# A third column picked by TensorE, and single rows fetched by SyncE, in a graph network with 400,000 edges

### What is the reference?

```python
# 12500 nodes, 400000 edges, float32
h = max(layernorm(x), 0)
msg = relu(h[src] + edge_attr @ Wl + bl)              # 400000 x 64
x = x + (h + segment_sum(msg, dst)) @ Wn + bn
h = max(layernorm(x), 0)
# twice, the second with its own weights:
hw = (z @ W.T).reshape(n, 4, 16)
alpha = leaky_relu(a_src[src] + a_dst[dst] + a_edge, 0.2)
ex = exp(alpha - segment_max(alpha, dst)[dst])
out = segment_sum(ex / segment_sum(ex, dst)[dst] * hw[src], dst) + b
```

### What was edited?

In the attention stages TensorE picks three columns of 25 and GpSimd gathers 22. The picked rows have 68 numbers: the score of a head takes the place of its column of ones, which VectorE writes back once the score is read. Picking, selecting and the next one-hot go column by column. In every fourth group of all three stages (31 of 125) one more column is not gathered: SyncE reads its 128 node numbers from SBUF, 32 at a time, and issues one transfer per row, a quarter of the rows in each group. Gathered rows have four buffers instead of two, GpSimd may run that far ahead, and ScalarE waits for an old store only before it overwrites its buffer.

```diff
-PICKS = 2
+PICKS = 3
 FEW = G - PICKS
+ROWS = P // AHEAD
+LOADS = 32
+QHALF = QUADS // 2
...
+def alone(q):
+    return q == 0
+
+def tiles_of(q, last, whole):
+    return whole if last or not alone(q) else whole - 1
...
+def fetch_rows(nc, m, sp, rows, column, table, lo, done):
+
+    for start in range(lo, lo + ROWS, LOADS):
+        _, nodes = nc.values_load_multi_w_load_instructions(
+            m.row_idx[0:1, start:start + LOADS], engines=[mybir.EngineType.SP], min_val=0, max_val=N - 1,
+            skip_runtime_bounds_check_because="they are numbers of nodes")
+        for e, node in enumerate(nodes):
+            sp.dma_start(rows[start + e:start + e + 1, column, :], table[bass.ds(node, 1), :]).then_inc(done, 16)
...
-    rows_g = [take(G, ROW) for _ in range(2)]
+    rows_g = [take(G, ROW)] + [m.area(q * G * ROW, G, ROW, of=m.stream) for q in range(AHEAD - 1)]
...
+            def load_row_idx(g):
+                sp.dma_start(m.row_idx[:, :], row_v[bass.ds(g * G + FEW - 1, 1), :], allow_slow_non_contiguous=True).then_inc(m.row_idx_in, 16)
...
+            def more_rows(q, i):
+                if alone(q):
+                    sp.wait_ge(m.row_idx_in, 16 * (i + 1 + (layer + 1) * QUADS))
+                    sp.sem_inc(m.turn, 1)
+                fetch_rows(nc, m, sp, rows_g[0], FEW - 1, m.att_table, q * ROWS, rows_in)
...
-            with sp.Fori(0, QUADS - 1) as i:
+            load_row_idx(0)
+            for q in range(AHEAD):
+                more_rows(q, 0)
+            load_row_idx(4)
+            with sp.Fori(0, QUADS - 2) as i:
                 for q in range(AHEAD):
                     more_idx(q, i)
                     more_inputs(q, i)
+                    more_rows(q, i + 1)
+                load_row_idx(4 * i + 8)
...
-                for t in range(FEW):
-                    pool.indirect_dma_start(rows_g[k][:, t, :], None, m.att_table,
-                                            bass.IndirectOffsetOnAxis(m.idx[:, q, t:t + 1], 0)).then_inc(gathered[k], 16)
+                for t in range(tiles_of(q, last, FEW)):
+                    pool.indirect_dma_start(rows_g[q][:, t, :], None, m.att_table,
+                                            bass.IndirectOffsetOnAxis(m.idx[:, q, t:t + 1], 0)).then_inc(gathered[q], 16)
...
+            def body(g, more=True):
+                pick(g, 0)
+                if more:
+                    spread_lane(g + 1)
+                for c in range(1, PICKS):
+                    pick(g, c)
...
             def body(q, g, i, ahead=2):
                 k, n = q % 2, 2 * i + q // 2
-                take_picked(k, g)
-                if ahead > 0:
-                    make_hot(g + 1)
+                for c in range(PICKS):
+                    take_picked(q, g, c)
+                    if ahead > 0:
+                        make_hot(g + 1, c)
...
-                dve.wait_ge(gathered[k], 16 * FEW * (n + 1))
-                nc.vector.tensor_tensor(raw, rows_g[k][:, :, ACC:ROW].rearrange("p g h -> p h g"), edge_term, ALU.add)
+                dve.wait_ge(gathered[q], 16 * (tiles_before(q, i, last, FEW) + tiles_earlier(q, layer)))
+                if alone(q) and not last:
+                    dve.wait_ge(rows_in, 16 * P * (i + 1))
+                by_edge = rows_g[q][:, 0:FEW, ACC:ROW].rearrange("p g h -> p h g")
+                by_pick = rows_g[q][:, FEW:G, 0:ACC].rearrange("p g (h c) -> p h g c", h=H)[:, :, :, C]
+                nc.vector.tensor_tensor(raw[:, :, 0:FEW], by_edge, edge_term[:, :, 0:FEW], ALU.add)
+                nc.vector.tensor_tensor(raw[:, :, FEW:G], by_pick, edge_term[:, :, FEW:G], ALU.add)
...
+                nc.vector.memset(by_pick, 1.0)
+                dve.drain()
```

More of the change, by code:

```diff
@@ L120, in __init__ @@
         self.idx_in = [ctx.enter_context(nc.semaphore(f"idx_in{q}")) for q in range(AHEAD)]
+        self.row_idx_in = ctx.enter_context(nc.semaphore("row_idx_in"))
+        self.gathered = [ctx.enter_context(nc.semaphore(f"gathered{q}")) for q in range(AHEAD)]
         self.turn = ctx.enter_context(nc.semaphore("turn"))
@@ L217, in area @@
         return v
[L220 to L225, removed]
 def idx_loads(q, passes):
@@ L237, in run_quads, with run_halves, tiles_before, tiles_in @@
             body(q, 4 * i + q, i)
-    body(0, 4 * QUADS, QUADS)
-def run_halves(eng, first, between, second, close=None):
-    for start, end, body in ((0, HALF, first), (HALF, PAIRS, second)):
+    body(0, 4 * QUADS, QUADS, last=True)
+def run_halves(eng, first, between, second):
+    for start, end, body in ((0, QHALF, first), (QHALF, QUADS, second)):
         with eng.Fori(start, end) as i:
[L245 to L248, removed]
+            for q in range(AHEAD):
+                body(q, 4 * i + q, i)
         if start == 0:
             between()
-    second(0, 2 * PAIRS, PAIRS)
+    second(0, 4 * QUADS, QUADS, last=True)
+def alone(q):
+    return q == 0
+def tiles_of(q, last, whole):
+    return whole if last or not alone(q) else whole - 1
+def tiles_before(q, i, last, whole):
+    return i * tiles_of(q, False, whole) + tiles_of(q, last, whole)
+def tiles_in(q, whole):
+    return QUADS * tiles_of(q, False, whole) + (whole if q == 0 else 0)
+def tiles_earlier(q, layer):
+    return tiles_in(q, G) + layer * tiles_in(q, FEW)
+def fetch_rows(nc, m, sp, rows, column, table, lo, done):
[5 more added lines that the diff above has]
+            sp.dma_start(rows[start + e:start + e + 1, column, :], table[bass.ds(node, 1), :]).then_inc(done, 16)
 def layer_norm(nc, dve, x, y, sq, stat, cols, std_wanted, std_ready, nth):
@@ L640, in message_edges @@
     attr_in = [sem(f"attr_in{k}") for k in range(2)]
-    gathered = [sem(f"gathered{k}") for k in range(2)]
+    gathered = m.gathered
+    rows_in = sem("rows_in")
     projected = sem("projected")
@@ L669, in message_edges @@
     attr = [m.area(k * G * P, G, P, parts=D + 1, of=m.stream) for k in range(2)]
[L670 to L675, removed]
+    rows_g = [m.area(q * G * D, G, D) for q in range(AHEAD)]
+    at = AHEAD * G * D
     keeps = m.area(at, D, W)
@@ L682, in message_edges @@
     rows_out = [m.area(at + k * G * D, G, D) for k in range(2)]
+    at += 2 * G * D
+    zeros = m.area(at, 500)
+    pick_src = m.area(at + 500, GROUPS, PICKS, dt=I32)
+    pick_place = m.area(at + 500 + GROUPS * PICKS, GROUPS, PICKS)
     SPLIT = ((0, 13), (13, G))
@@ L686, in message_edges @@
     BANK = 8
-    READY = 4
+    READY = 8
     lanes = m.psum[:, 3072:3072 + LO]
@@ L735, in more_attr @@
                     load_attr(q % 2, 4 * i + q + 2)
+                def more_rows(q, i):
+                    if alone(q):
+                        sp.wait_ge(m.row_idx_in, 16 * (i + 1))
+                        sp.sem_inc(m.turn, 1)
+                    fetch_rows(nc, m, sp, rows_g[0], G - 1, m.relu_table, q * ROWS, rows_in)
                 for k in range(2):
                     load_attr(k, k)
-                with sp.Fori(0, QUADS - 1) as i:
+                for q in range(AHEAD):
+                    more_rows(q, 0)
+                load_row_idx(4)
+                with sp.Fori(0, QUADS - 2) as i:
                     for q in range(AHEAD):
@@ L742, in stream @@
                         more_attr(q, i)
+                        more_rows(q, i + 1)
+                    load_row_idx(4 * i + 8)
+                for q in range(AHEAD):
+                    more_idx(q, QUADS - 2)
+                    more_attr(q, QUADS - 2)
+                    more_rows(q, QUADS - 1)
                 more_idx(0, QUADS - 1)
@@ L757, in _, with body @@
             nc.gpsimd.iota(m.node_ids[:, :], pattern=[[1, NJ]], base=E, channel_multiplier=NJ).then_inc(lanes_ready, 1)
-            def body(q, g, i):
-                k = q % 2
+            def body(q, g, i, last=False):
                 pool.wait_ge(m.idx_in[q], 16 * (i + 1))
-                pool.wait_ge(projected, READY + 2 * (4 * i + q) - 2)
+                pool.wait_ge(projected, 2 * (4 * i + q) + 2)
                 pool.sem_inc(m.turn, 1)
-                for t in range(G):
-                    pool.indirect_dma_start(rows_g[k][:, t, :], None, m.relu_table,
-                                            bass.IndirectOffsetOnAxis(m.idx[:, q, t:t + 1], 0)).then_inc(gathered[k], 16)
+                for t in range(tiles_of(q, last, G)):
+                    pool.indirect_dma_start(rows_g[q][:, t, :], None, m.relu_table,
+                                            bass.IndirectOffsetOnAxis(m.idx[:, q, t:t + 1], 0)).then_inc(gathered[q], 16)
             def between():
@@ L794, in _, with project @@
                 nc.tensor.matmul(ps_count, zero[:, 0:HI], zero[:, HI:HI + LO], start=(slot == 0), stop=False).then_inc(counted, 1)
-            def project(k, g, n):
-                pe.wait_ge(attr_in[k], 16 * (n + 1))
+            def project(q, g, i, last=False):
+                k = q % 2
+                pe.wait_ge(attr_in[k], 16 * (2 * i + q // 2 + 1))
                 for half, (lo, hi) in enumerate(SPLIT):
```

(118 more changed lines are left out.)

32 lines of the change are left out of this document (20 added, 12 removed).

### What does the profiler show before the change?

One profiled execution on the slowest core, in us unless ns is written; L12 is line 12 of the kernel. 1 busy time (PEld: TensorE's weight loads), 2 busy tenths in 40 slices (PEclk: granted clock), 3 DMA queues, 4 the chain that ended last, 5 costly groups with the idle time before them and its releaser, 6 DMA issues. The chain is left out here.

```text
span 12104.4 us, 101312 instructions
## 1 busy us (share of the span) xinstructions
PE 7451.0 (62%) x33423; PEld 4115.3 (34%) x33423; DVE 5995.9 (50%) x6201; ACT 2618.5 (22%) x2519; POOL 8961.9 (74%) x9383
## 2 busy tenths in 40 slices
PE   4555555444444467777777777735777777777772
PEld 3444444333333333333333333322333333333331
DVE  5555554111111256656565656534666566666664
ACT  1222221221222122222222222212222222222221
POOL 6777777777777767777777777767777777777775
PEclk7666666555555578888888888857888888888886
DMA  5333333333333122222222222212222222222222
GB/s 135 81 81 78 78 81 77 80 81 77 79 81 78 32 61 63 65 62 66 62 66 62 66 62 66 62 45 48 63 65 63 66 63 66 63 65 63 65 63 65
DMA packets 517923, 830.16 MB, mean 69 GB/s; under 512 B 306825, under 2 KB 311532, under 8 KB 508890
## 3 DMA queue, kind: packets, MB, share of 16 engines
q0 software_dynamic: 299968, 326.02, 15.1%
q10 hardware_dynamic: 75996, 339.90, 7.2%
q1 hardware_dynamic: 141918, 163.77, 6.0%
HBM read 471.99 MB, written 361.81 MB: 69 GB/s over the span
## 5 line engine op out<-in xcount | busy, mean ns | idle before, releaser
L1392 POOL DMA_INDIRECT work<-att_table,idx x5750 | 5461.8, 950 | 1796.1 <-issue 1752.7
L766 POOL DMA_INDIRECT work<-relu_table,idx x3125 | 2963.6, 948 | 961.4 <-issue 952.5
L808 PE MATMUL psum<-work,ident 128*128 128x512 f32 x1000 | 746.3, 902 | 1760.0 <-DMA work<-relu_table,idx 1760.0
L941 DVE TENSOR_TENSOR_SCAN work<-work,psum 128x1664 f32<-128x1664 f32 x125 | 452.6, 3621 | 2642.9 <-ACT psum L841 2642.9
L1411 PE MATMUL psum<-h_nodes,dst_hi 128*128 128x504 bf16 x6000 | 1746.8, 462 | 12.1 <-DVE dst_hi L1480 12.1
L1402 PE MATMUL psum<-ident,chunk_tmp 128*128 128x128 f32 x1000 | 305.5, 461 | 2102.7 <-DVE chunk_tmp L1475 2102.7
L1411 PE MATMUL psum<-h_nodes,dst_lo 128*128 128x504 bf16 x6000 | 1315.9, 376 | 0.0
L802 PE MATMUL psum<-w_edge,stream 65*128 65x64 f32 x6250 | 1054.0, 345 | 172.2 <-ACT psum L841 172.2
L802 PEld LDWEIGHTS psum<-w_edge,stream 65*128 65x128 f32 x6250 | 1015.0, 257 | 332.5 <-ACT psum L841 330.9
L1524 DVE TENSOR_TENSOR psum<-work,psum 128x1700 f32<-128x1700 f32 x250 | 810.2, 3241 | 480.0 <-ACT work L1436 480.0
L1411 PEld LDWEIGHTS psum<-h_nodes,dst_hi 128*128 128x128 bf16 x6000 | 715.4, 119 | 974.8 <-issue 555.3
(11 more groups left out here) (254 smaller groups left out, 7435.8 us busy)
## 6 DMA issues: line engine op xcount, KB each, us to landing
edge_rows<-work ACTq DMA_DIRECT2D x250, 900.0 KB, 3.7
stream<-in_edge_attr SPq DMA_DIRECT2D x125, 800.0 KB
edge_sums<-work ACTq DMA_DIRECT2D x125, 800.0 KB, 3.3
work<-att_table,idx POOLq DMA_INDIRECT x5750, 2.5
work<-relu_table,idx POOLq DMA_INDIRECT x3125
work<-adst_edges SPq DMA_DIRECT2D x250, 50.0 KB
work<-att_table SPq DMA_DIRECT2D x2, 3528.0 KB, 14.9
adst_edges<-work ACTq DMA_DIRECT2D x1, 6250.0 KB
```

Of the source, the lines that this page charges most:

```text
L766: pool.indirect_dma_start(rows_g[k][:, t, :], None, m.relu_table, bass.IndirectOffsetOnAxis(m.idx[:, q, t:t + 1], 0)).then_inc(gathered[k] ...
L808: last_one = nc.tensor.matmul(proj[:, (t - lo) * D:(end - lo) * D], m.ident[:, :], rows_g[k][:, t:end, :].rearrange("p g c -> p (g c)"), s ...
L941: nc.vector.tensor_tensor_scan(sums[k].rearrange("p c g -> p (c g)"), keeps.rearrange("p c g -> p (c g)"), terms.rearrange("p c g -> p (c ...
L1392: pool.indirect_dma_start(rows_g[k][:, t, :], None, m.att_table, bass.IndirectOffsetOnAxis(m.idx[:, q, t:t + 1], 0)).then_inc(gathered[k], 16)
```

### How fast was the old version?

| | |
|---|---|
| median of 3 runs | 12103.59 us (12098.7 to 12104.62) |
| the profiled execution's own time | 12106.36 us, span 12104.4 us |
| TensorE (PE) busy | 7451.0 us, 62% |
| VectorE (DVE) busy | 5995.9 us, 50% |
| ScalarE (ACT) busy | 2618.5 us, 22% |
| GpSimd (POOL) busy | 8961.9 us, 74% |
| gathers, attention | 5750 of 950 ns, 1796.1 us idle before them |
| gathers, message | 3125 of 948 ns, 961.4 us idle before them |
| mean granted TensorE clock | 0.747 of full speed |

### What was predicted before the run?

GpSimd's gather issue was taken to set the pace in all three edge stages. From 12104 us, 343 gathers at 1.255 us take off 430 and set-up, first rows and split copies add some 40: predicted 11720 us, range 11650 to 11960.

### What happened to the run time?

The edit saved 3.6% of the run time.

The kernel took 11661.62 us (median of 4 runs, 11657.34 to 11663.53), against 12104.1 us before: ratio 0.9635, 95% interval 0.9618 to 0.9652, or 442.5 us less. The forecast was 11720 us with a range from 11650 to 11960; the time lies in the range, near its low end.

A forecast was written before the change was run, and what follows sets the result against it.

The forecast's parts named there:

- 343 gathers at 1.255 us, 430 us, all on the path: All three edge stages: GpSimd drops 312 attention and 31 message gathers, all on the path that sets the end, 430 us.
- TensorE: 8.6 us a column, about 27 us a group, hardly any slack, the clock holds: Attention groups: three picked columns of 68-number rows and their lane fit under 27.3 us; full clock needs TensorE hardly idling.
- VectorE fits, about 26 us of chain: Attention groups: with a third pick and some small operations, VectorE's chain takes about 26 us, under the 27.3 us period.
- SyncE: 16 to 20 us a group; its last quarter may hold VectorE 2 or 3 us in every fourth group: Row fetches: 32 rows and loading their numbers take 16 to 20 us; the last quarter's delay stays within VectorE's slack.
- Set-up, first rows and split copies: 40 us: The first 128 rows of a stage, the wider set-up and the split copies cost some 40 us in all.
- An attention gather keeps its 1.255 us: Attention groups: spacing stays 1.255 us a gather, so 21.75 gathers on average set a period of about 27.3 us.
- The way to a slower kernel: 1.0 us per row on SyncE, 13200 us: SyncE's 128 rows set 33 us a group in place of 28.9, kernel about 13200 us; slower given 0.13.

### Why was the prediction right, and where its terms were off?

**The main cause.** GpSimd issues the gathers one after the other and nothing else sets the time: 1.2548 us from one to the next before, 1.2516 after, in the steady stretch of both with issue as the only thing before each. The change takes 343 of 8875 gathers off. Put back one part at a time, each part costs what its gathers cost: without SyncE's rows (93 gathers more) the kernel took 11778.27 us, 116.7 over the 11661.62 of the full change, where 93 x 1.2516 = 116.4; with two picks (250 more) it took 11977.97, 316.4 over, where the product is 312.9; with neither (343 more) 12091.56, 429.9 over, where it is 429.3. The remaining 13.5 us (ratio 0.9988, interval 0.9978 to 0.9998) belong to the buffers, waits, order and shorter rows. Together that is the difference from before, 443 us. No run has the third pick and the rows with two buffers, so what the buffers are worth beside them is not shown.

**343 gathers at 1.255 us, 430 us, all on the path.** Right: putting all 343 back costs 429.9 us. That it fits to a microsecond is closer than the runs can tell, since the interval of that kernel's time is some 12 us to either side.

**TensorE: 8.6 us a column, about 27 us a group, hardly any slack, the clock holds.** Right, the group within 3%. Timed from start to start with nothing in the way, a column is 8.53 us and a group 26.27 (with two gathers fewer a group). At a period of 27.2 us TensorE was 97.6% busy and the granted clock 1.00, the 2.4 GHz level; with two picks it idled 30% of the stretch and the mean was 0.84. So the third pick filled idle time, and with it the mean clock rose. The Trainium skill, page "TensorE: Matmul & The Clock Gate", section "Wait — 56ns, not 53.3ns?", gives columns / 2.4 GHz plus about 2.5 ns from start to start for back-to-back matmuls once the array is warm; for 476 columns an estimate by it is 200.8 ns, 8.43 us for 42. The trace has 8.53 us, 1% more. The slack was small but real: with two gathers fewer a group the kernel gained only 175.8 of 626 us, because TensorE, 100% busy, took over as the limit.

**VectorE fits, about 26 us of chain.** Right, and a little less: after the change it waited 2.1 us of the 27.2 us a group for gathers, which leaves 25.1. It did not set the period: with two gathers fewer a group it waited for TensorE 121.7 us in 95 groups.

**SyncE: 16 to 20 us a group; its last quarter may hold VectorE 2 or 3 us in every fourth group.** The first part was right: 3.1 us to the first row and 14.2 us for 32. The second failed. Of the 23 groups of that kind in 2500 us, SyncE's rows ended VectorE's wait in two, for 2.5 us in all: the rows had landed when the gathers that VectorE awaits anyway did. The margin was thin. VectorE went on 1.3 to 1.9 us after the last row was issued, and where it does wait for rows, with two transfers per row, it goes on 1.0 to 1.5 us after.

**Set-up, first rows and split copies: 40 us.** This is the term that was mis-sized, and the main reason that the forecast came out 58 us too high; most of the rest is the shorter gathers of the next paragraph. The first 128 rows of a stage did take 59.8 us, and VectorE waited 30.0 us for them in the first group. But GpSimd ran on into the four buffers without a pause (with two it would have been held at least 14 us, an estimate: it began the third group's gathers at about 4327 us, and VectorE took up the first group's rows at 4340.95), and the chain behind it, faster than its period, caught up. The two attention stretches, set-up and node sums included, became 203.1 and 204.7 us shorter, where 156 gathers at 1.2548 us alone are 195.8: nothing was lost there. The forecast added up costs beside the limiting engine as if they were on its path. They are real where that engine is no longer the limit: with two gathers fewer a group, where TensorE set 26.27 us, each attention stretch became 86 us shorter and not the 119 that the period promises. This error and the next one have the same sign, and the range only just held both: the time lies 12 us above its low end.

**An attention gather keeps its 1.255 us.** Nearly: it became 1.2516 us, some 17 us over 5438 gathers, not foreseen. The median gather lasted 947 ns in both kernels; what went are long ones: 79 of 1993 took over 1.0 us before, 14 of 1998 after, in the same 2500 us. With neither the third pick nor the rows it was 34 of 2000, and that kernel took 13.5 us less than before, so most of it seems to come with the four buffers, the later waits, the order or the shorter rows; which of them is open.

**The way to a slower kernel: 1.0 us per row on SyncE, 13200 us.** The mechanism exists, the price was too high. A row cost 0.44 us (14.2 / 32), and reading 32 numbers 2.07 us, once per 32. With two transfers per row a group took 31.0 us, about 30 of them SyncE's own work and over GpSimd's 27, and the kernel took 12762.65 us. So the rows are free only because they fit under GpSimd's period.

### What carries over to other kernels?

When one engine's queue never waits and the others wait for it, take its period as the unit: each piece of work taken off is worth its spacing, whatever the others then do, until the next engine's own period is reached. Work out each other engine's period before and after, and add costs only where they lie on the limiting queue; a late start elsewhere is free if buffers let the limiting engine run on and the rest is faster than it, as here by 0.95 us a group over 125 groups, and costs its time again once that slack is spent. The next limit is cheap to find: leave out a little more of the limiting engine's work and see where the gain stops, here 0.95 us a group further on.

### What did the runs show of the hardware?

The instructions of SyncE's row fetch, 5000 to 7500 us after the change (duration in ns, least, median and greatest), from the view of one line and that of the row numbers' tile:

```profile
L284 SPq FUSED_REGOPS  x2950: 37/37/43, 5004.9 to 7499.7; - x197
L284 SPq MOVE work<-att_table x2950: 29/29/38, 5005.0 to 7499.7; - x197
L284 SPq DMA_DIRECT2D work<-att_table x2950: 224/228/980, 5005.1 to 7499.8; - x197
```

```profile
L280 SPq TENSOR_LOAD <-row_idx x93: 2034/2068/2080, 5002.8 to 7495.0; - x93
```

A transfer of one row takes SyncE 228 ns of issue, with its address work and gaps 0.44 us. A gather takes GpSimd 1.25 us for 128 rows, 9.8 ns a row, so SyncE is 45 times dearer per row and pays here only because it had the time to spare. The Trainium skill, page "DMA: Bandwidth & Descriptors", section "Issuing engine by pattern", names GpSimd for indirect transfers and calls those issued from SyncE or ScalarE generally faster. Both fit: one transfer takes 0.44 us of SyncE against 1.25 us of GpSimd, but it carries one row and the other 128; no run here issues the same transfer from both.

TensorE held a mean granted clock of 1.00 through the whole 2500 us stretch at 100% busy, with two gathers fewer a group: in that stretch work without a pause drew no lower level.
